# Attention and expert-choice feed-forward on one core: a row list made in four pieces, the order of the first experts' lists, and unread products on TensorE

**Trace summary.** The page is one execution under the profiler, slowest core; times in us unless marked ns, Lnnn a source line. Parts: engine busy times, 40 slices in busy tenths (PEclk is TensorE's granted clock), DMA queues, the critical chain, the costliest instruction groups (busy, mean ns, idle before and its releaser), DMA issues.

```text
span 440.6 us, 5594 instructions
## 1 busy us (share of the span) xinstructions
PE 364.5 (83%) x1631; PEld 241.7 (55%) x1631; DVE 235.1 (53%) x882; ACT 147.7 (34%) x350; POOL 165.2 (37%) x250
## 2 busy tenths in 40 slices
PE   5899999899998980112599999999999999999920
PEld 3788886567775650002337566474655657464610
DVE  2555553787889888887753736513130311059450
ACT  1433332344685884330031120402213030347600
POOL 0310053001467884000343442436334253564853
PEclk9999998999999995555589999989999999999985
DMA  8845443600133554800111352514433162689641
GB/s 276 285 137 177 156 126 117 218 2 1 48 121 105 185 178 137 9 0 2 49 49 51 79 114 61 82 51 99 118 81 50 45 131 87 112 280 372 222 145 48
DMA packets 49631, 50.75 MB, mean 115 GB/s; under 512 B 12138, under 2 KB 42563, under 8 KB 49603
## 3 DMA queue, kind: packets, MB, share of 16 engines
q1 hardware_dynamic: 43650, 40.32, 30.2%
q0 software_dynamic: 5952, 10.10, 11.4%
HBM read 32.97 MB, written 17.43 MB: 114 GB/s over the span
## 4 chain that ended last, share of the span: by engine, by line
PE 62%; DVE 14%; POOL 10%; issue 6%; DMA 3%; ACT 1%; POOLq 0%; SPq 0%; DVEq 0%; ACTq 0%
PE ps L808 16%; PE ps L779 15%; PE ps L614 6%; PE ps L622 6%; PE ps L598 6%; PE ps L753 4%; PE ps L692 3%; POOL rstd L1390 3%; DVE qexp L1016 2%; PE ps L705 2%; DMA out<-h_all 1%; PE ps L766 1%; DMA heads<-ysum,idx 1%; POOL ysum L1443 1%; DVE ht_all L1132 1%
## 5 line engine op out<-in xcount | busy, mean ns | idle before, releaser
L808 PE MATMUL ps<-wdn_s,ht_all 128*128 128x256 f32 (+1 forms) x384 | 97.0, 399 | 0.0
L779 PE MATMUL ps<-xgt,wup_s 128*128 128x512 f32 (+1 forms) x192 | 88.7, 615 | 0.0
L808 PEld LDWEIGHTS ps<-wdn_s,ht_all 128*128 128x128 f32 (+1 forms) x384 | 68.9, 192 | 25.5 <-issue 18.4
L1338 ACT ACTIVATE ht_all<-ps,bup_s 128x512 f32<-128x512 f32 (+1 forms) x48 | 33.0, 687 | 126.8 <-PE ps L779 126.8
L1436 POOL DMA_INDIRECT xg<-table,idx x32 | 32.4, 1013 | 92.1 <-DVE idx L1139 54.1
L779 PEld LDWEIGHTS ps<-xgt,wup_s 128*128 128x128 f32 (+1 forms) x192 | 33.7, 184 | 47.9 <-issue 47.9
L1443 POOL DMA_INDIRECT ysum<-yb,idx x24 | 40.6, 1690 | 48.2 <-DVE yb L1170 42.7
L1170 DVE TENSOR_SCALAR yb<-ps,gate 128x256 f32<-128x256 f32 x24 | 11.6, 484 | 57.4 <-PE ps L808 57.4
L598 PE MATMUL ps<-wqkv_s,heads 128*128 128x264 f32 x128 | 33.1, 406 | 7.0 <-DMA heads<-xt 5.2
L705 PE MATMUL ps<-wp_s,turned 128*128 128x264 f32 x128 | 33.7, 385 | 0.0
L598 PEld LDWEIGHTS ps<-wqkv_s,heads 128*128 128x128 f32 x128 | 25.5, 201 | 11.9 <-issue 7.3
(11 more groups left out here) (189 smaller groups left out, 519.1 us busy)
## 6 DMA issues: line engine op xcount, KB each, us to landing
wdn_s<-wdn SPq DMA_DIRECT2D x8, 640.0 KB
heads<-xt SPq DMA_DIRECT2D x8, 512.0 KB, 3.7
h_all<-x SPq DMA_DIRECT2D x8, 512.0 KB, 5.9
ht_all<-xtq SPq DMA_DIRECT2D x8, 512.0 KB, 3.7
table<-x SPq DMA_DIRECT2D x32, 128.0 KB, 1.7
ysum<-x SPq DMA_DIRECT2D x32, 128.0 KB, 1.8
h_all<-ysum SPq DMA_DIRECT2D x8, 512.0 KB, 8.7
out<-h_all SPq DMA_DIRECT2D x8, 512.0 KB, 6.1
```

The costliest lines, as they stand in the source:

```text
L779: mm = pe.matmul(ps[0:width, f % 2, :], wup_s[:, c, f * P:f * P + width], xgt[:, c, :], start=(c == 0), stop=(c == C - 1))
L808: mm = pe.matmul(ps[:, bank, 0:D], mid[0:rows_, f, j * P:(j + 1) * P], wdn_s[0:rows_, f, :], start=(f == 0), stop=(f == FT - 1))
L1338: act.activation(mid[0:width, f, :], ps[0:width, f % 2, :], ACT.Silu, bias=bup_s[0:width, e // GS, f:f + 1]).then_inc(s_mid, 1)
```

**Starting point.**

- time, median of 3 runs: 440.31 us (439.63 to 442.09)
- profiled execution: 442.52 us, of which the span is 440.6 us
- busy in the span: TensorE, VectorE, GpSimd, ScalarE: 83%, 53%, 37%, 34%
- mean granted clock of TensorE: 0.91
- share of the chain that ended last: TensorE, VectorE, GpSimd: 62%, 14%, 10%

**Computes.**

```python
x = L0_attn_H                                            # 1 x 4096 x 256, float32
x = _layernorm(x + _L0_attn_ref(x, ...))
# _L0_ffn_ref:
logits = xf @ Wr + br
Sm = jax.nn.softmax(logits, axis=-1)                     # 4096 x 8
G_t, idx_t = jax.lax.top_k(Sm.T, k)                      # k = 512 tokens for each expert
tokens = xf[idx]
mid = jax.nn.silu(einsum('keh,ehf->kef', tokens, Wu) + bu)   # 256 -> 682
out = einsum('kef,efh->keh', mid, W_down) + b_down           # 682 -> 256
y = zeros_like(xf).at[idx].add(G[..., None] * out)
x = _layernorm(x + y)
```

**Patch.**

- `spread(0)` writes `hot` in four instructions of eight token tiles each, every one with its own step of the semaphore; `lists(0)` waits before each group of eight products. The later lists wait for a count that is three higher.
- VectorE's order in front of the experts becomes `spread(1)`, `guess(0)`, `numbers(1)`, `settle(0)`, `gates(0)`, `guess(1)`, `spread(2)`, `settle(1)`. `expert(0)` no longer makes `spread(2)`.
- TensorE's order becomes `lists(0)`, two unread products, `lists(1)`, `turn(0)`, `count_second(0)`, one unread product. `count_second(1)` moves into expert 0, behind its second slice.
- `warm(count, width)` issues products of the identity with `wup_s` into PSUM bank 5 that nothing reads: two of 512 columns behind `lists(0)`, one of 256 between the second and the third group of rows of `turn(0)`, and one of 256 in front of expert 0.

```diff
+FIRSTS = 4
@@ TensorE
             def lists(e):
-                pe.wait_ge(s_hot, e + 1)
+                if e:
+                    pe.wait_ge(s_hot, e + FIRSTS)
                 for s in range(NT):
+                    if e == 0 and s % (NT // FIRSTS) == 0:
+                        pe.wait_ge(s_hot, s // (NT // FIRSTS) + 1)
                     mm = pe.matmul(ps[:, 6, 0:2 * KT], hot[:, :, s], pay[:, s].rearrange("p w k -> p (w k)"),
...
                 for k in range(KT):
                     if e == 0:
+                        if k == KT // 2:
+                            warm(1, BLK // 2)
                         pe.wait_ge(s_first[k], 16)
...
                     mm.then_inc(s_umm, 1)
+                    if e == 0 and f == 1:
+                        count_second(1)
...
+            def warm(count, width):
+
+                for _ in range(count):
+                    pe.matmul(ps[:, 5, 0:width], ident, wup_s[:, 0, 0:width], start=True, stop=True)
+
             lists(0)
-            for r in range(2):
-                count_second(r)
+            pe.wait_ge(s_wup, 16)
+            warm(2, BLK)
+            lists(1)
             turn(0)
-            lists(1)
+            count_second(0)
+            warm(1, BLK // 2)
@@ VectorE
-                dve.tensor_tensor(hot, part.to_broadcast([P, P, NT]), iotas[:], ALU.is_equal).then_inc(s_hot, 1)
+                pieces = 1 if e else FIRSTS
+                for q in range(pieces):
+                    at = slice(q * NT // pieces, (q + 1) * NT // pieces)
+                    dve.tensor_tensor(hot[:, :, at], part[:, :, at].to_broadcast([P, P, NT // pieces]), iotas[:, :, at],
+                                      ALU.is_equal).then_inc(s_hot, 1)
...
                 else:
-                    spread(e + 2)
+                    if e:
+                        spread(e + 2)
...
-            for r in range(2):
-                guess(r)
-                settle(r)
             spread(1)
+            guess(0)
+            numbers(1)
+            settle(0)
             gates(0)
-            numbers(1)
+            guess(1)
+            spread(2)
+            settle(1)
             for e in range(LATE):
                 expert(e)
```

**Outcome.** Run time went down by 0.79%.

Thirteen runs of the changed kernel have a median of 437.34 us, thirteen of the kernel before 440.76 us. The ratio is 0.9921, with a 95% interval from 0.9896 to 0.9946: 3.5 us less (2.4 to 4.6). The forecast was 438.1, a gain of 2.2.

What follows compares the result with a forecast made beforehand. A chain of waits through VectorE and TensorE sets expert 0's start, then TensorE bounds the kernel. Gains of 1.75 (second list off the path) and 0.45 us (clock) make 2.2 off the 440.31 median: 438.1, range 436.0 to 440.5.

Steps and rivals of the forecast that it cites:

- The hold: Gather beside the second list's one-hot rows: second issue held until 0.81 us behind them, first issue not held.
- So the gather gains nothing: Gather before expert 0: last rows land at 215.2 us as before, copies end at 217.0.
- The second list off the path: Before expert 0: `lists(1)` ends at 212.1, so expert 0 starts at 217.2 instead of 218.98, gaining 1.75 us.
- The pieces: First list's one-hot rows: four instructions, 0.61 us start to start; row numbers come 1.35 us earlier.
- The clock: TensorE's clock around expert 0's start: unread products bring the rise 0.95 us sooner after the start, gaining 0.45 us.
- The rounds and the third list: Search rounds and third list, moved around expert 0's start: cost nothing, TensorE waits for nothing, 0.8 us to spare.
- No hold: Rival at the gather: issues not held, last rows 1.3 us sooner, time 437.1 us; chance 0.14.
- The clock up at the start: Rival at expert 0: full clock at its start, 1.75 + 2.74 less a 0.4 wait, 436.3 us; chance 0.13.
- First issue held: Rival at the gather: first issue is held too, expert 0 starts at 218.2, time 439.1 us; chance 0.10.
- slow pieces: Rival in the first list: eight-element rows run at one element per cycle, 1.27 us a piece, 440.4 us; chance 0.07.
- More falls: Rival in later experts: clock falls behind more lists, 439.8 us with one more, 441.5 from the second; chance 0.08.

Runs made afterwards that it cites:

- the order alone: Kernel before with only the new order of first two lists and rounds; first list in one instruction, third list inside expert 0, no unread products: ratio 1.0075.
- one piece under the new order: Changed kernel with the first list's one-hot rows in one instruction again: ratio 0.9914 against the kernel before.
- both lists in pieces: Changed kernel with the second list's one-hot rows in four instructions as well: ratio 0.9903 against the kernel before; without any unread products 0.9898.
- the pieces alone: Kernel before with only the first list's one-hot rows in four instructions, old order kept: ratio 0.9973.
- third list back: Changed kernel with the third list's preparation and one-hot rows back inside expert 0, before its rounds: ratio 0.9987 against the kernel before.
- all three with spread products: Changed kernel with first and second lists' rows in four instructions, unread products spread over TensorE's gaps: ratios 0.9881, 0.9893, and 0.9845 with one more product.
- one product more inside the list: Unread products spread over TensorE's gaps, two of 256 columns inside the second list's products instead of one: ratio 0.9845 against the kernel before, median 435.11 us.

**Why the prediction was right, and where it was off.**

- **The hold.** Right, to 0.1 us: the second issue is held to 0.8 behind the one-hot rows, the first is not, and the last rows land where they did. "So the gather gains nothing" is the sum of two effects of one size: the pieces bring 1.3 us, the new order takes them back. Each was shown apart: the last transposes come 12.80 us after the preparation in the kernel before and in the changed one, 14.10 with the order alone, and with one piece under the new order 14.08; both lists in pieces start expert 0 1.18 sooner, 0.95 of it from the issues.
- **The second list off the path.** Forecast 1.75, measured 1.87: 217.2 was forecast with the preparation at 202.41, 14.8 after it, and it is 14.70. The 0.2 for a wait and an uncovered first weight load was nearly right (0.14 of issue in the chain).
- **The pieces.** Forecast 0.61 from start to start; the chain has 0.61 for the first and the timeline 2.49 us in all, against 2.51 forecast.
- **The clock: the term that was mis-sized, and credited to the wrong thing.** I took 0.45 us from the unread products. The rise came 1.6 and 1.8 us sooner after the start than in before's execution, worth 0.8 to 0.9, but so it did without these products (2.2 and 1.5 sooner). So the reason given for the term failed, and that its sign was right is luck as far as the runs show. What brought the rise forward stays open: two executions of one text differ by up to 0.7 us, the order alone had 5.2, the pieces alone, in the old order, 3.1, and of the kernel before only one execution was profiled.
- **The rounds and the third list.** "Cost nothing" held for the changed kernel: no wait. But I read it as a move that does not matter. Without it the new order makes TensorE wait 1.9 us, and on its own is slower than the kernel before. My sum had counted expert 0's rounds with the third list already moved, and so never priced the move.
- **The rest.** Forecast 2.2, measured 3.5 (2.4 to 4.6). The start of the third list accounts for 2.5. What the other 1 us is stays open: the falls of the clock behind expert 2's list (seen in the executions before, third list back, and all three with spread products, not in the other nine), the tail (0.7 us here) and the interval can each account for most of it or all. How often a fall comes in either kernel was not measured.
- **The rivals.** No hold: wrong. The clock up at the start: not in the change, but within reach; with one product more inside the list the first eight product instructions took 3.67 us. That is 1.9 less than in the changed kernel and some 2.5 less than before, whose first eight took about 6.2 (an estimate: 9.76 for sixteen in the earlier trace rows, less 3.54 for eight at full clock). I had 2.74 less a wait of 0.4, and no such wait came. First issue held, slow pieces: wrong. More falls: none in the two profiled executions of the change.

**What to carry to other kernels.**

Before moving work in front of a software-issued gather, look at what the other engine has in its place then: here one VectorE instruction of 2.3 us beside it cost the gather 1.3 us, as much as the pieces had gained, and cutting that instruction into four gave most of it back. A part of a change that "costs nothing" has to be priced by its absence too, in the order that the rest of the change makes. Unread products have to be judged by where the clock stands when the work that needs it begins: in the change's places an early rise was lost at 212.2, before expert 0, and nothing was gained over the kernel without them; spread over the way to expert 0 they brought the third list forward by 2.1 to 2.7 us, against the kernel with both lists in pieces and none of them.

**What the runs showed of the hardware that was not expected.**

- A wait of 1.9 us on TensorE within up products at full rate was followed by a fall of the clock in one kernel (order alone) and by none in another (third list back), so it cost 1.7 us more in the one.
- In the changed kernel the clock rose at 208.75 us, 0.8 us behind two unread products of 512 columns, and 3.4 us later it was back at half, with a list, transposes and an unread product of 256 columns in between. Such an early rise stands in seven of the eight profiled executions with unread products (not in that with the first list in one piece) and in none of the six without.
- The unchanged first part of the program took between 200.4 and 205.7 us, a spread larger than what the change brings.
